# Side units of 256 to 384 tokens between the scores and P.V, and a longer tail schedule, in an attention and FFN layer on 8 cores

**Profiler page.** One profiled execution on the slowest core, in us unless ns is written; L12 is line 12 of the kernel. 1 busy time (PEld: TensorE's weight loads), 2 busy tenths in 40 slices (PEclk: granted clock), 3 DMA queues, 4 the chain that ended last, 5 costly groups with the idle time before them and its releaser, 6 DMA issues.

```text
span 1331.5 us, 32450 instructions; the slowest of 8 cores (1313.5 to 1331.5 us)
## 1 busy us (share of the span) xinstructions
PE 1152.2 (87%) x12960; PEld 472.7 (35%) x12960; DVE 554.5 (42%) x945; ACT 1117.7 (84%) x1190; POOL 90.6 (7%) x98
## 2 busy tenths in 40 slices
PE   1667999999999999999999999957799878977764
PEld 0454345335335335434434434411133222222221
DVE  6593332332333333333333333203446575565645
ACT  1345999999999999999999999979978997897923
POOL 3232000000100100100100000200000001001000
PEclk9988999999999999999999999999899999998986
DMA  9754001400500500500500000290001226215111
GB/s 245 159 156 86 4 11 37 70 10 11 97 10 10 97 10 7 93 10 11 97 10 10 11 9 11 59 181 9 10 9 65 72 104 167 65 48 167 48 34 63
DMA packets 72883, 79.45 MB, mean 60 GB/s; under 512 B 55840, under 2 KB 55968, under 8 KB 69664
## 3 DMA queue, kind: packets, MB, share of 16 engines
q0 software_dynamic: 36000, 49.30, 16.3%
q1 hardware_dynamic: 36448, 27.99, 8.6%
q10 hardware_dynamic: 288, 0.10, 0.0%
HBM read 64.91 MB, written 21.36 MB: 65 GB/s over the span
## 4 chain that ended last, share of the span: by engine, by line
PE 73%; DMA 9%; ACT 8%; issue 6%; DVE 4%; DVEq 0%; POOL 0%; SPq 0%; ACTq 0%; POOLq 0%
PE banks_ps L1141 18%; PE banks_ps L1157 16%; PE banks_ps L1018 13%; PE banks_ps L1031 9%; PE banks_ps L1127 8%; ACT PT_sb L961 8%; PE banks_ps L1168 3%; DMA wq_sb<-wqkv 3%; DMA zb_sb<-rd 2%; DMA rd<-zr_sb 1%; DMA zc_sb<-zd 1%; PE banks_ps L1087 1%; DMA xhq_sb<-x 1%; PE banks_ps L1065 1%; DMA zd<-zacc_sb 1%
## 5 line engine op out<-in xcount | busy, mean ns | idle before, releaser
L961 ACT ACTIVATE PT_sb<-banks_ps,negB_sb 128x1024 bf16<-128x1024 f32 x1024 | 1046.1, 1130 | 84.0 <-PE banks_ps L1143 83.0
L1157 PE MATMUL banks_ps<-PT_sb,v_sb 128*64 128x512 bf16 x1024 | 320.7, 395 | 10.1 <-DVE pvs_sb L659 8.9
L1159 PE MATMUL banks_ps<-PT_sb,v_sb 128*64 128x512 bf16 x1024 | 320.8, 395 | 0.0
L1141 PE MATMUL banks_ps<-qT_sb,kT_sb 64*128 64x512 bf16 x768 | 232.7, 383 | 31.5 <-ACT PT_sb L961 30.1
L1143 PE MATMUL banks_ps<-qT_sb,kT_sb 64*128 64x512 bf16 x768 | 233.6, 384 | 0.0
L1018 PE MATMUL banks_ps<-xhq_sb,wq_sb 128*64 128x512 bf16 x1536 | 196.9, 387 | 35.1 <-DVE xhq_sb L540 18.5
L1157 PEld LDWEIGHTS banks_ps<-PT_sb,v_sb 128*64 128x64 bf16 x1024 | 70.7, 108 | 230.5 <-issue 230.5
L1127 PE MATMUL banks_ps<-PT_sb,onesb_sb 128*32 128x512 bf16 x2048 | 136.7, 388 | 5.0 <-DVE xhq_sb L791 3.4
L1031 PEld LDWEIGHTS banks_ps<-wq_sb,xhq_sb 128*64 128x64 bf16 x4096 | 125.3, 111 | 29.8 <-issue 21.8
L1018 PEld LDWEIGHTS banks_ps<-xhq_sb,wq_sb 128*64 128x64 bf16 x1536 | 92.1, 111 | 122.5 <-issue 73.4
L1031 PE MATMUL banks_ps<-wq_sb,xhq_sb 128*64 128x128 bf16 x4096 | 134.7, 221 | 0.2 <-issue 0.2
(11 more groups left out here) (109 smaller groups left out, 773.3 us busy)
## 6 DMA issues: line engine op xcount, KB each, us to landing
PT_sb<-x SPq DMA_DIRECT2D x32, 512.0 KB, 7.3
zb_sb<-rd SPq DMA_DIRECT2D x64, 128.0 KB, 3.9
xhq_sb<-x POOLq DMA_DIRECT2D x16, 512.0 KB, 12.0
wq_sb<-wqkv POOLq DMA_DIRECT2D x24, 256.0 KB, 13.3
kv<-kT_sb POOLq DMA_DIRECT2D x6, 1024.0 KB, 4.7
kv<-v_sb POOLq DMA_DIRECT2D x6, 1024.0 KB, 10.1
kT_sb<-kv POOLq DMA_DIRECT2D x6, 1024.0 KB, 7.2
v_sb<-kv POOLq DMA_DIRECT2D x6, 1024.0 KB, 9.2
```

What stands on the lines that cost most here:

```text
L961: s.activation(out=PT_sb[:, (i % 16) * 1024:(i % 16) * 1024 + 1024], in_=score_ps[:, (i % 3) * 1024:(i % 3) * 1024 + 1024], func=AF.Exp, b ...
L1141: t.matmul(score_ps[:, o:o + 512], kT_sb[0:64, k0:k0 + 128], q[0:64, :], start=True, stop=True)
L1157: t.matmul(pv_ps[0:64, :], v_sb[:, vc:vc + 64], PT_sb[:, pt:pt + 512], start=a, stop=b, skip_group_check=True)
L1159: ins = t.matmul(pv_ps[64:128, :], v_sb[:, vc + 64:vc + 128], PT_sb[:, pt + 512:pt + 1024], start=a, stop=b, skip_group_check=True)
```

**Timings so far.**

| what | before |
|---|---|
| time, median of 3 (range) | 1331.37 us (1330.77 to 1331.74) |
| profiled execution: time / span of the slowest core | 1333.04 us / 1331.5 us |
| spans of the 8 cores | 1313.5 to 1331.5 us |
| TensorE (PE) busy | 1152.2 us, 87% |
| ScalarE (ACT) busy | 1117.7 us, 84% |
| VectorE (DVE) busy | 554.5 us, 42% |
| chain that ended last, by engine | PE 73%, DMA 9%, ACT 8%, issue 6%, DVE 4% |
| idle of ACT before its exponentials | 84.0 us of the span, 83.0 of it for the scores' second matmul |

**Computes.**

```python
# x: (4, 4096, 1024); 16 heads of 64
h = layernorm(x) * ln_gamma + ln_beta
q, k, v = split(h @ w_qkv + b_qkv)                  # per head
attn = softmax(q k^T / 8)                           # 4096 x 4096 per head
a = x + (attn @ v) @ w_out + b_out                  # the layer adds x once more:
x = layernorm(x + a)
s = x @ Win + bin_                                  # 1024 -> 64
g = sum_h(relu(s * W1 + b1) * W2) + b2              # 64 x 16 -> 64
x = layernorm(x + g @ Wout + bout)
```

**Patch.** Q, K and V of the next pair are cut into 32 units of 256 to 384 tokens (with the four bound units, 36: one for each double step that has no Z). The unit or Z of a double step is issued between its scores and its P.V. The key-norm bound sums its squares by 4 matmuls of 512 columns instead of 16 of one column. The tail units follow a table that begins 16 double steps before phase 2, with slab 0's output projection. In phase 2, K and V of a pair are fetched in two separately awaited transfers, and the residual loads, stores, bias and reciprocal steps are placed anew. Cut to its core:

```diff
@@ -27,6 +27,12 @@
 PHASE2 = NPAIR * DSTEPS
 TOTAL = NIT * RUN
+CUTS = {"Q": [(320 * i, 320) for i in range(4)] + [(1280 + 256 * i, 256) for i in range(3)],
+        "K": [(320 * i, 320) for i in range(12)] + [(3840, 256)],
+        "V": [(1024 * i + o, w) for i in range(4) for o, w in ((0, 384), (384, 384), (768, 256))]}
+TAIL0 = PHASE2 - 16
...
@@ -48,58 +54,38 @@
...
-    groups = [("Q", n) for n in range(4)] + [("K", n) for n in range(8)]
-    groups += [("V", n) for n in range(8)]
-    u, bounds = {}, 0
-    for gap in range(DSTEPS // 4):
-        d = 4 * gap + 1
-        if gap in (2, 5, 7, 9):
-            u[d + 2] = ("B", bounds, 0, 1)
-            bounds += 1
-        else:
-            u[d] = groups.pop(0) + (0, 1)
-            d += 1
-        kind, n = groups.pop(0)
-        u[d], u[d + 1] = (kind, n, 0, 2), (kind, n, 1, 2)
+    q, k, v, b = ([(kind, n) for n in range(w)] for kind, w in (("Q", 7), ("K", 13), ("V", 12), ("B", 4)))
+    order = q + k[:2] + b[:1] + k[2:9] + b[1:2] + k[9:] + v[:2] + b[2:3] + v[2:4] + b[3:] + v[4:]
+    return {4 * (i // 3) + 1 + i % 3: u for i, u in enumerate(order)}
+def tail_units():
+    rows = """O0 -- O0, O0 -- O0, O0 -- O0, O0 O0 --,
+        O1 T0 T0, O1 -- T0, T0 -- S0, H0 O1 H0, H0 O1 H0, H0 O1 H0, H0 H0 G0, F0 O1 F0,
+        F0 O1 F0, F0 O1 F0, F0 T1 F0, T1 T1 T1, S1 H1 H1, H1 O2 H1, H1 O2 H1, H1 O2 H1,
+        G1 O2 F1, O2 F1 F1, O2 F1 F1, O2 F1 F1, O2 F1 T2, T2 -- --, -- T2 --, T2 S2 H2,
+        H2 H2 H2, H2 H2 H2, H2 G2 F2, F2 F2 F2, F2 F2 F2, F2 -- --"""
+    u, count = {}, {}
+    for gap, row in enumerate(rows.split(",")):
+        for k, name in enumerate(row.split()):
+            if name == "--":
+                continue
+            n = count[name] = count.get(name, -1) + 1
+            part = (n // 2, n % 2) if name[0] in "OF" else (n, 0)
+            u[TAIL0 + 4 * gap + 1 + k] = (name[0], int(name[1])) + part
     return u
...
     at = {}
-    unit = {u: step_of(k) for k, u in enumerate(TAIL) if u}
+    unit = {u: D for D, u in TAIL.items()}
...
-        return at.get(("y", s - 2, tt), TOTAL) + 9
+        return at.get(("y", s - 2, tt), TOTAL) + (7 if s == 2 else 24)
...
 def unit_at(D):
     if D % 4 == 0:
-        return ("Z", D // 4 - 1, 0, 1) if D else None
-    if D >= PHASE2:
-        return TAIL[slot_at(D)] if slot_at(D) < len(TAIL) else None
+        return ("Z", D // 4 - 1) if D else None
+    if D >= TAIL0:
+        return TAIL.get(D)
     return UNITS[D % DSTEPS] if D < PHASE2 - DSTEPS else None
...
+                    def restore_k(p):
+                        kb = kv_buf(p)
+                        g.wait_ge(d_sp[p % 2], 32 * (p // 2 + 1))
+                        g.wait_ge(t_pv, 24 + 6 - p)
+                        g.dma_start(out=kT_sb[:, kb:kb + T_FULL], in_=kv_hbm[p, 0]
+                                    ).then_inc(d_kv[p % 2], 16)
+                    def restore_v(p):
+                        kb = kv_buf(p)
+                        g.wait_ge(d_z[3], 32 * (24 + 6 - p))
+                        g.dma_start(out=v_sb[:, kb:kb + T_FULL], in_=kv_hbm[p, 1]
+                                    ).then_inc(d_vv[p % 2], 16)
...
-                    residual(0)
-                    residual(1)
+                    for tt in range(4):
+                        residual(0, tt)
...
-                    restore(5)
-                    restore(4)
-                    restore(3)
-                    store(0)
-                    residual(2)
-                    restore(2)
-                    restore(1)
-                    store(1)
-                    restore(0)
-                    residual(3)
-                    store(2)
+                    g.wait_ge(d_z[3], 32 * 22)
+                    for tt in range(4):
+                        residual(1, tt)
+                    restore_k(5)
+                    restore_v(5)
+                    restore_k(4)
+                    for tt in range(2):
+                        store(0, tt)
+                        residual(2, tt)
+                    restore_v(4)
+                    restore_k(3)
+                    for tt in range(2, 4):
+                        store(0, tt)
+                        residual(2, tt)
+                    restore_v(3)
+                    restore_k(2)
+                    restore_v(2)
+                    store(1, 0)
+                    restore_k(1)
+                    residual(3, 0)
+                    store(1, 1)
+                    residual(3, 1)
+                    restore_v(1)
+                    for tt in range(2, 4):
+                        store(1, tt)
+                        residual(3, tt)
+                    restore_k(0)
+                    restore_v(0)
+                    for tt in range(4):
+                        store(2, tt)
...
-                                v.tensor_reduce(nm_sb[:, ci:ci + 1], misc_ps[:, 0:16],
+                                v.tensor_reduce(nm_sb[:, ci:ci + 1], misc_ps,
...
                     for D in range(TOTAL):
-                        if D and D % RUN == 0:
-                            pv_out(D // RUN - 1)
                         u = unit_at(D)
                         if u and u[0] == "Z":
                             read_sums(u[1])
-                        elif u and D < PHASE2:
+                            if D % RUN == 0:
+                                pv_out(D // RUN - 1)
+                        elif u and D < TAIL0:
                             read_unit(D // DSTEPS + 1, u)
                         elif u:
                             read_tail(u)
                         if D in CHORE_AT:
                             chore(CHORE_AT[D])
-                        if PHASE2 - 20 <= D < PHASE2 - 15:
-                            split_bias(D - (PHASE2 - 20))
-                        if D == PHASE2 - 15:
+                        if TAIL0 - 14 <= D < TAIL0 - 9:
+                            split_bias(D - (TAIL0 - 14))
+                        if D == TAIL0 - 9:
                             v.memset(gT_sb[64:67, :], 1.0)
-                        if PHASE2 - 10 <= D < PHASE2 - 2:
-                            x_plus_bias((D - (PHASE2 - 10)) // 4, (D - (PHASE2 - 10)) % 4)
-                        if D >= RUN and D % RUN == 8:
+                        if TAIL0 - 4 <= D < TAIL0:
+                            x_plus_bias(0, D - (TAIL0 - 4))
+                        if PHASE2 - 6 <= D < PHASE2 - 2:
+                            x_plus_bias(1, D - (PHASE2 - 6))
+                        if D >= RUN and D % RUN == 6:
                             reciprocals(D // RUN - 1)
                         if D >= RUN and D % RUN == 14:
                             finish(D // RUN - 1)
...
-                    def k_or_q(ps, p, r, n, kcs):
-                        for kc in kcs:
+                    def k_or_q(ps, p, r, x0):
+                        for kc in range(8):
                             for h in range(2):
                                 ins = t.matmul(ps[64 * h:64 * h + 64, :],
                                                wq(p, r, kc, 64 * h, 64 * h + 64),
-                                               xhT(kc, n * 512, n * 512 + 512),
+                                               xhT(kc, x0, x0 + ps.shape[-1]),
                                                start=kc == 0, stop=kc == 7,
                                                skip_group_check=True)
                         return ins
...
-                        if ci < 3:
-                            t.wait_ge(v_sq, 3 * p + ci + 3 if p else 5)
-                            sq, cols = (sq_sb, 16) if p else (sq0_sb, 48)
-                            for c in range(cols):
+                        if ci < 3 and p:
+                            t.wait_ge(v_sq, 3 * p + ci + 3)
+                            for g in range(4):
+                                ins = t.matmul(misc_ps[32 * g:32 * g + 32, :], onesb_sb[:, 0:32],
+                                               sq_sb[:, g * 512:g * 512 + 512],
+                                               start=True, stop=True, skip_group_check=True)
...
-                        kind, n, part, parts = u
+                        kind, n = u
                         if kind == "B":
                             bound(p, n)
                             return
-                        m = MISC[kind, p, n]
-                        if part == 0:
-                            t.wait_ge(v_m, m)
-                            if kind == "Q" and n == 0:
-                                t.wait_ge(d_w[p % 2], 48 * (p // 2 + 1))
+                        x0, w = CUTS[kind][n]
+                        t.wait_ge(v_m, MISC[kind, p, n])
+                        if kind == "Q" and n == 0:
+                            t.wait_ge(d_w[p % 2], 48 * (p // 2 + 1))
                         if kind == "V":
-                            ins = values(misc_ps, p, n, range(4 // parts * part, 4 // parts * (part + 1)))
-                        else:
```

(106 more changed lines are left out.)

11 lines of the change are left out of this document (3 added, 8 removed).

**Effect.** Change in run time: -1.6%.

The changed kernel takes 1307.82 us (median of 4) against 1331.07 us: a ratio of 0.9843, 95% interval 0.9806 to 0.988: 23 us less by the medians, 21 us by the ratio. 42 us less were forecast; the time lies in the forecast's range, at its upper end. The profiled execution took 1316.14 us, the longest of the four (the others 1303.49 to 1309.59 us), and its span was 1314.6 us, on core 6; what it loses is at the upper end.

A forecast was written before the change was run, and what follows sets the result against it. The prediction took TensorE to set the pace in phase 1, almost balanced with ScalarE, and phase 2 to hold ScalarE idle time. Sum: 1331 - 21 - 14 - 10 + 3 = 1289 us, range 1266 to 1315 us.

The forecast's parts named there:

- the output projections spread and begun 16 steps earlier: Phase 2: 24 projection units overrun by about 0.9 us each, 21 us; spread among light units, two thirds absorbed, 14 us.
- the later and split transfers: Phase 2: VectorE waits less for these transfers, which gives some 10 us more of ScalarE's idle time.
- the heavy first rows: First rows of the new tail table, falling in phase 1: perhaps 3 us lost there.
- Phase 1: 21 us: Gain in the span with projection units: 13 us from bubbles plus 8 us from bound sums and even load.
- units between scores and P.V: Phase 1: the unit's wait falls together with the shape-change bubble; some 20 units per pair in seven pairs, 13 us.
- shorter bound sums and an even load: Phase 1: shorter sums, and fewer ScalarE gaps in which TensorE overruns, give another 8 us.
- bubbles of 0.09 us: Phase 1: a unit waiting for its bank starts 0.30 us after P.V, one without a wait 0.21 us.
- The way to the other side: Phase 1: waiting for VectorE to empty the bank costs 0.25 us in 252 units, 63 us: 1352 us; slower, chance 0.09.

**Why the prediction was half right.**

**The main cause of the measured gain is the tail schedule.** The forecast had 14 us for the output projections spread and begun 16 steps earlier, 10 us for the later and split transfers, and 3 us lost to the heavy first rows: 21 us less. Steps 336 to 511 take 388.1 us instead of 406.7 us (median of the cores), 18.6 us less, and with the tail schedule alone and phase 1 as before the kernel's ratio is 0.9839, some 21 us, as much as the whole change (0.9843).

The sum was right, but by luck: its terms were not. Before the change VectorE waited in three places of the tail for a transfer (core 3: twice for row sums, once for a residual load), and behind each of them TensorE stood still for VectorE. First the three waits of VectorE, in brackets, then those of TensorE in the same order (us in total, times, longest):

```profile
897.58 0.69 DVE L679 TENSOR_TENSOR pvs_sb<-pvs_sb,zb_sb 128x512 f32<-128x512 f32 x1 [14.20 <-DMA zb_sb<-rd]
...
1115.26 0.69 DVE L679 TENSOR_TENSOR pvs_sb<-pvs_sb,zb_sb 128x512 f32<-128x512 f32 x1 [3.04 <-DMA zb_sb<-rd]
...
1217.38 1.23 DVE L709 SCALAR_TENSOR_TENSOR xhq_sb<-xhq_sb 128x1024 f32<-128x1024 f32 x1 [7.85 <-DMA xhq_sb<-x]
...
PE banks_ps L1157 <- DVE pvs_sb L659: 8.9, 2, 8.7
PE banks_ps L1127 <- DVE xhq_sb L791: 3.4, 1, 3.4
...
PE banks_ps L1195 <- DVE zacc_sb L652: 6.9, 1, 6.9
```

The four double steps that hold these waits (354, 449, 450 and 490) took 28.2 us before and take 10.3 us now (median of the cores): 17.9 of the 18.6 us. All other steps of the tail together went from 379.5 to 377.9 us. So the transfers and the places of VectorE's work on them, put at 10 us, gave nearly all. The projections, put at 14 less 3 us, gave next to nothing: the 16 steps from 384 on, where they stood back to back, went from 42.8 to 35.7 us, but the 16 from 368 on, where a third of them now stands, from 32.9 to 39.9 us, 7 us and not 3. Which of the moved transfers gave what was not separated by a run. That at the first of the three places it was the row sums shows also in the chain that ended last of the kernel before, where all four of their transfers, among them the two that end in zb, lie on it:

```profile
858.14 7.57 DMA zd<-zacc_sb
865.76 12.62 DMA zc_sb<-zd
879.10 9.21 DMA rd<-zr_sb
888.88 8.53 DMA zb_sb<-rd
```

and in the same chain after the change, where the second half is gone (the residual of slab 1, 2 MB, no longer goes out ahead of them):

```profile
861.11 7.70 DMA zd<-zacc_sb
868.87 13.81 DMA zc_sb<-zd
```

**The step that failed is "Phase 1: 21 us".** Phase 1 was to gain 13 us by units between scores and P.V and 8 us by shorter bound sums and an even load. Measured with the reciprocals of phase 1 put back to the eighth step of a run, it gained 8.6 us (731.4 to 722.8 us for steps 0 to 336, median of the cores); as changed, the median core gained 2.8 us and the slowest, core 6, lost 8. Two things were wrong in the forecast.

First, 13 us were to come from bubbles of 0.09 us that a unit was said to pay for having to wait for its bank. With the small cuts and the unit behind P.V again, units that have to wait by their program, but find the bank empty, start 0.21 to 0.22 us after the last P.V matmul, just as units without a wait (0.21 us). The 0.30 us read before the change were a real wait, for VectorE to empty 512 columns (0.75 us, ended 0.15 us ahead of the unit's start), not a price of waiting. The bubble that does exist is that of a change of shape: from scores (64 rows) to matmuls of 128 rows 0.31 us pass, against 0.21 us within one shape, and there are two such changes in a step in either order. The Trainium skill's page "TensorEngine Tiling (Array Packing)", in Key Properties, says that a change of tiling mode drains TensorE; the 0.31 us against 0.21 us agree. The place ahead of P.V saved 5 us (727.6 to 722.4 us for steps 0 to 336 on the core that took least), the cuts and the shorter bound sums 3 us (730.8 to 727.6 us), where 8 us were put. TensorE's busy time per pair (48 double steps) fell by 2.4 us, but the pair by 1.3 us: the windows view of one pair before, and with the reciprocals put back (PE busy first, ACT busy fourth):

```profile
435.70:539.90 104.20, 103.82 (x1334) 44.98 (x1332) 34.27 (x59) 98.63 (x101) 3.78 (x5) 1.00 0.21 38
```

```profile
430.10:533.00 102.90, 101.43 (x1426) 50.11 (x1424) 38.19 (x72) 99.95 (x99) 3.78 (x5) 1.00 0.21 39
```

TensorE was busy all but 0.4 us of the pair; now it idles 1.5 us of it and ScalarE 3.0 us instead of 5.6 us: this reads as if the two alternate as the limit, so that a saving on one is worth only a part; no run tried it by itself.

Second, the forecast passed over the reciprocals, moved from the eighth to the sixth step of a run. That cost some 7 to 10 us, each kernel compared with the kernel before beside it: with their place in phase 1 put back alone the ratio goes from 0.9843, and 0.9825 when measured again, to 0.9764 (by the medians, from 23 us less than before to 30 us less), and steps 0 to 336 take 722.4 to 724.7 us on every core instead of 722.6 to 739.2 us. With the spill of K and V moved instead and the reciprocals left early, the row sums are back after 3.5 to 3.7 us and steps 0 to 336 take 722.3 to 725.5 us. The chain of causes: two spills of 1 MB stretch the row sums' two small transfers from 3.6 to as much as 16.6 us; VectorE waits for them in order, up to 3.9 us; the only bank is not emptied; TensorE idles 2.1 us in the case followed on core 6; its clock falls to 1.2 GHz for 3.4 us; ScalarE idles 3.4 us. Which cores are hit differs from run to run, but the time is that of the slowest core.

**The way to the other side was half seen.** The forecast's worst case was that each unit waits for VectorE to empty the bank. In steps 0 to 336 TensorE waits for the bank by 11.1 us on core 6, five times, and by almost nothing on core 3: not the emptying was too slow, but VectorE came to it late, because of a wait that stood ahead of it in its order.

**What to carry to other kernels.**

When a single buffer is refilled in every step, look at each wait of the engine that empties it, not only at its busy time: a wait for a transfer that stood harmless two steps later becomes a wait of TensorE, and costs more when the clock falls behind it. Before pricing a bubble by the distance of two starts, find one place with the wait already met: if the distance is the same as without a wait, it was the buffer and not the semaphore. In a balanced pair of engines a saving on one is worth what the other leaves idle, so size it by both. And before pricing a stage by its many steps, look for the few that are far longer than their neighbours: four of 175 steps held 17.9 of the 18.6 us that the tail gained.

**What the runs showed of the hardware.**

Two transfers of 8 KB in a row took 3.6 us undisturbed and 12 to 16.6 us beside two of 1 MB; with these moved out of their way they took 3.5 to 3.7 us again. Which cores had 12 and which 16 us changed from run to run. An idle of TensorE of 2.12 us was followed by 3.4 us at the lower of its two clock levels (granted clock 0.5; P.V matmuls of 0.63 us instead of 0.38 us). The Trainium skill's page "TensorE: Matmul & The Clock Gate", Part 1, says that the clock is set by how busy the array has been of late; the nine falls at the ninth step of a pair agree, and the trace with the waits taken away has none there. The length of one idle did not settle it: on core 6 idles of 2.33 and 2.69 us at the same step of two other pairs were followed by no fall.
